# A selective state-space block on 8 cores: a new order of head, loop and tail, and half of one convolution on ScalarE and VectorE

## The chip, the cores and the metric

The kernel runs on the 8 cores of one Trainium2 chip, the same program on each. A core has five engines, each with its own in-order queue: PE (TensorE, matrix products and transposes into PSUM), VectorE (DVE in the rows), ScalarE (ACT), GpSimd (POOL, which here works in SBUF alone) and SyncE (SP, which issues transfers). They meet through semaphores. The metric is the device time of the slowest core, the median of several runs.

## The reference

For 4 sequences of 1024 tokens of width 256 (all in fp32):

```
xn = layernorm(x)
xc = silu(causal_conv4(xn) + conv_b)             # depthwise, 4 taps
delta = softplus(xc @ Wd.T + bd);  B = xc @ Wb.T;  C = xc @ Wc.T     # 16 states
h = exp(A * delta) * h + delta * xc * B          # a scan over the tokens, 256 x 16 states
y = sum over states (h * C)
gate = sigmoid(xn @ Wg.T + bg)
out = x + (y * gate) @ Wo.T + bo
        + xn @ int4_rounded(kernel) + bias + (xn @ a) @ b
```

## The kernel before

Each core makes the output of 512 tokens, "main" (T = 512, in TT = 4 tiles of 128 tokens, that is PAIRS = 2 pairs of tiles). The state that comes into them from the 512 tokens ahead ("prefix") is found without a scan, as a weighted sum over the prefix. The 256 channels lie as HALVES = 2 halves of 128 partitions. All order is written out by hand, one block per engine.

**Head.** VectorE and GpSimd make the layer norm, PE warms itself with 36 products of zeros (`keep_busy`, L870), transposes the normalised tokens (L744), and convolves half 0 of the channels by products with diagonal matrices of the taps (`convolve`, L757, bank 4 for the prefix and 5 for main). Half 1 is convolved by ScalarE (`last_taps`, L412) and VectorE (`convolve_main`, L583). ScalarE applies Silu (L421, L424). PE makes delta (`project_delta`, L772), which for main waits for all four `xc`; ScalarE applies Softplus. VectorE makes the four residual steps of the rounding of the 256x256 kernel (`quantise_residual`, L653 to L660), the running sums of the prefix (L673), `u` = delta * xc (L680), the rest of the rounding with the adapter's product added (`quantise_rest`, L664 to L667, result `Wff`), the copies of B and C (L690, L691), and the first four `ub` products (L610). PE makes the adapter's product (L881), B and C (L836), transposes `u` (L801) and makes B of the prefix (`project_bp`, L781).

**States.** For each state n: ScalarE makes the exponentials of both token blocks (`state_exps`, L442) three states ahead; GpSimd multiplies the prefix ones with u (L351) and makes `ub` = u * B by token (L362; one tile of four by ScalarE, L461); PE spreads B of the prefix over the partitions (`fill_b`, L789, always into bank 0) and turns `ub` back to channels (`turn_ub`, L815, a ring of banks 1 to 3); VectorE sums the state from the prefix (`start_state`, L601, reads bank 0) and scans (`scan`, L624), for both halves; PE turns the scanned states to tokens (`turn_states`, L847, banks 4 and 5), ScalarE multiplies them with C (`times_c`, L452), and PE adds them up in banks 6 and 7 (`sum_states`, L861). `fill_b(n+1)` may run once `start_state(n)` has read bank 0. The gate (`project_gate`, L823, two halves; its Tanh on ScalarE L468) is made in the iterations of states 0 and 1.

**Tail.** The scan of state 15 goes by two parts of the tokens. Its products with C are VectorE's, added at once to those of state 14 (L714). PE makes xn @ Wff for the four tiles (`linear`, L830) in the last two iterations, sums, VectorE applies the gate (`yg`, L724), PE adds the output projection onto the same banks (L929), VectorE adds x and the biases (`xb`, from GpSimd) (L731), and SyncE stores.

PE's order of the loop:

```
for n in range(STATE):
    fill_b(n + 1); turn_ub(n + 1, 1)
    project_gate(n)                   # n = 0, 1
    sum_states(n - 1, 0); sum_states(n - 1, 1)
    turn_states(n, 0); turn_states(n, 1)
    turn_ub(n + 2, 0)
```

Of the kernel before, what the change touches and what calls it, by code (L numbers as in the profile page):

```python
# [31 lines left out]
def build_program(L, D, STATE, TAPS, RANK):  # L32
# [6 lines left out]
    WARM_UPS = 36  # L39
# [29 lines left out]
    with ExitStack() as ctx:  # L69
# [70 lines left out]
        out_tile = lambda tt: banks[:, (3, 3, 0, 1)[tt], (tt == 1) * D:((tt == 1) + 1) * D]  # L140
# [126 lines left out]
        def _(sp):  # L267
            sp.dma_start(x_tok[:, PREFIX, 0:TT // 2], x_tiles[PREFIX][:, 0:TT // 2]).then_inc(x_loaded[PREFIX], 16)
            sp.dma_start(ident[:], ident_in).then_inc(ident_loaded, 16)
# [19 lines left out]
        def _(pool):  # L289
# [89 lines left out]
            pool.wait_ge(rest_loaded, 16 * 3)
# [3 lines left out]
                                    ALU.add).then_inc(xb_ready, 1)  # L383

        @block.scalar
        def _(act):
# [113 lines left out]
            for n in range(STATE):  # L500
# [11 lines left out]
        @block.vector
        def _(dve):
# [458 lines left out]
```

## Time and profile before

| | |
|---|---|
| median of 3 runs | 115.49 us (114.88 to 116.15) |
| the profiled execution | 116.2 us |
| its span on the slowest core, core 0 | 114.7 us |
| spans of the others | 112.0 to 114.5 us |
| busy on core 0: PE, DVE, ACT, POOL | 101.1, 89.2, 78.4, 76.4 us |

The span runs from the first to the last instruction of a core. A row of an engine "in order of time" gives the start in us from the start of the span, the time of the row's instructions from the first start to the last end, the engine, the source line, the operation, output and inputs, shapes, and how many (x4). In square brackets stands the idle time of the engine just before and what ended it. An fp32 product stands as two matrix instructions for wide operands, so counts there are double. Consecutive instructions of an engine overlap a little, so the distance of two starts is the better measure of what one costs.

### The profile page before, as it was taken

Reading aid. Unit: us, or ns where it says so; the run is one execution under the profiler, and the core shown is the slowest. Engines: PE = TensorE matmul, PEld = TensorE weight load, DVE = VectorE, ACT = ScalarE, POOL = GpSimd, SP = SyncE. Lnnn points to the kernel's source line nnn. Section 1 sums busy time; section 2 is a strip of 40 time slices with the busy share of each in tenths; the row PEclk is TensorE's granted clock in tenths of the full one; section 3 lists DMA queues with packets and bytes.
Section 4 is the critical chain, followed back from the end, with each engine's and each line's share of the span. In section 5 each row is a group of like instructions: output and inputs, shape, how many; then the busy total and the mean of one; then the engine's idle time right before and its main releaser. Section 6 shows DMA issues by size and latency. Waiting matters only on the chain.

```text
span 114.7 us, 2385 instructions; the slowest of 8 cores (112.0 to 114.7 us)
## 1 busy us (share of the span) xinstructions
PE 101.1 (88%) x612; PEld 75.2 (66%) x612; DVE 89.2 (78%) x168; ACT 78.4 (68%) x133; POOL 76.4 (67%) x101
## 2 busy tenths in 40 slices
PE   3999999999986889969988899889898988999880
PEld 1334546444686775738976788679687976987650
DVE  0458295996985898482999999999999999987450
ACT  0092437159696970999999999999999997550000
POOL 3064316761628699199999999999999999920000
PEclk9999999999995556999999999999999999999997
DMA  1999100000000000000000000000000000000014
GB/s 41 258 261 277 40 0 3 0 0 6 3 0 3 0 0 0 0 0 6 0 3 0 0 6 0 0 3 6 0 0 0 3 6 0 0 0 0 6 57 126
DMA packets 3756, 3.19 MB, mean 28 GB/s; under 512 B 912, under 2 KB 3600, under 8 KB 3744
## 3 DMA queue, kind: packets, MB, share of 16 engines
q1 hardware_dynamic: 2656, 2.23, 6.6%
q10 hardware_dynamic: 1088, 0.81, 2.6%
q8 instruction: 6, 0.10, 0.4%
q14 instruction: 6, 0.05, 0.1%
HBM read 2.51 MB, written 0.52 MB: 27 GB/s over the span
## 4 chain that ended last, share of the span: by engine, by line
PE 62%; issue 13%; ACT 13%; DVE 8%; POOL 0%; DVEq 0%; ACTq 0%; POOLq 0%
PE banks L861 14%; PE banks L847 11%; PE banks L870 10%; ACT hc_tok L452 9%; PE banks L757 6%; PE banks L815 4%; PE banks L789 3%; PE banks L929 3%; PE banks L830 3%; PE banks L823 3%; ACT exps L442 2%; PE banks L772 2%; DVE exps L601 2%; PE banks L744 2%; DVE u L680 1%
## 5 line engine op out<-in xcount | busy, mean ns | idle before, releaser
L351 POOL TENSOR_TENSOR exps<-exps,u 128x1024 f32<-128x1024 f32 (+1 forms) x18 | 38.4, 2137 | 7.3 <-ACT exps L442 7.2
L624 DVE TENSOR_TENSOR_SCAN hist<-exps,h,banks 128x512 f32<-128x512 f32 (+1 forms) x32 | 38.2, 1234 | 0.5 <-DVE exps L601 0.5
L442 ACT ACTIVATE exps<-steps,a_col 128x1024 f32<-128x1024 f32 x32 | 36.7, 1256 | 0.0
L601 DVE SCALAR_TENSOR_TENSOR exps<-exps,prefix_counts_sb,banks 128x512 f32<-128x512 f32 x32 | 22.6, 741 | 6.5 <-PE banks L789 5.7
L452 ACT ACTIVATE hc_tok<-banks,bc_tok 128x256 f32<-128x256 f32 x60 | 25.2, 599 | 2.8 <-PE banks L847 2.8
L861 PE MATMUL banks<-ident_sb,hc_tok 128*128 128x128 f32 x120 | 18.4, 279 | 5.8 <-ACT hc_tok L452 3.8
L362 POOL TENSOR_SCALAR ub_tok<-u_tok,bc_tok 128x256 f32<-128x256 f32 x47 | 22.0, 495 | 0.5 <-ACT u_tok L489 0.5
L815 PE MATMUL banks<-ident_sb,ub_tok 128*128 128x128 f32 x128 | 20.6, 291 | 0.0
L861 PEld LDWEIGHTS banks<-ident_sb,hc_tok 128*128 128x128 f32 x120 | 12.7, 140 | 11.7 <-issue 11.6
L847 PE MATMUL banks<-ident_sb,hist 128*128 128x128 f32 x128 | 17.0, 273 | 0.1
L815 PEld LDWEIGHTS banks<-ident_sb,ub_tok 128*128 128x128 f32 x128 | 16.5, 151 | 0.0
L847 PEld LDWEIGHTS banks<-ident_sb,hist 128*128 128x128 f32 x128 | 14.6, 141 | 1.5 <-issue 1.4
L870 PE MATMUL banks<-warm 128*128 128x512 bf16 x38 | 11.4, 468 | 1.7 <-POOL warm L299 1.7
L789 PE MATMUL banks<-ident_sb,bp_tok 128*128 128x128 f32 x64 | 10.6, 292 | 1.6 <-DVE bp_tok L695 0.9
L870 PEld LDWEIGHTS banks<-warm 128*128 128x128 bf16 x38 | 4.3, 115 | 7.9 <-issue 5.5
L789 PEld LDWEIGHTS banks<-ident_sb,bp_tok 128*128 128x128 f32 x64 | 7.9, 147 | 2.1 <-issue 2.1
L461 ACT ACTIVATE ub_tok<-u_tok,bc_tok 128x256 f32<-128x256 f32 x13 | 8.0, 619 | 0.1
L757 PE MATMUL banks<-xn,taps 128*128 128x512 f32 x16 | 7.4, 597 | 0.2 <-issue 0.2
L772 PE MATMUL banks<-xc,WdT 128*128 128x512 f32 x16 | 7.3, 598 | 0.0
L527 DVE BATCH_NORM_STATS2 stats<-x_tok 128x6 f32<-128x256 f32 x8 | 2.8, 410 | 4.3 <-DMA x_tok<-x 4.3
L772 PEld LDWEIGHTS banks<-xc,WdT 128*128 128x128 f32 x16 | 3.0, 190 | 3.7 <-issue 3.7
L395 ACT ACT_TABLE_LOAD x1 | 1.3, 1283 | 5.8 <-DMA cols_sb<-cols 5.8
(101 smaller groups left out, 105.9 us busy)
## 6 DMA issues: line engine op xcount, KB each, us to landing
x_tok<-x SPq DMA_DIRECT2D x2, 256.0 KB, 4.9
x_tok<-x ACTq DMA_DIRECT2D x2, 256.0 KB, 5.2
WdT<-wd_t SPq DMA_DIRECT2D x1, 256.0 KB, 7.8
kern_sb<-kern ACTq DMA_DIRECT2D x1, 256.0 KB, 9.1
bias_sb<-bias SPq DMA_DIRECT2D x1, 256.0 KB, 7.2
WgT<-wg_t SPq DMA_DIRECT2D x1, 256.0 KB, 7.5
WoT<-wo_t SPq DMA_DIRECT2D x1, 256.0 KB, 7.7
out<-xn_tok SPq DMA_DIRECT2D x1, 256.0 KB, 3.0
```

The costliest lines, as they stand in the source:

```text
L351: nc.gpsimd.tensor_tensor(eu, eu, u[:, PREFIX, halves], ALU.mult).then_inc(eu_ready, halves.stop - halves.start)
L362: ins = nc.gpsimd.tensor_scalar(ub_tok_slot(n)[:, tt], u_tok[:, tt], bc_tok[:, tt, n:n + 1], 0.0, ALU.mult, ALU.add)
L442: nc.scalar.activation(exps[:, n % EXPS, h].rearrange("p c t -> p (c t)"), steps[:, h].rearrange("p c t -> p (c t)"), ACT.Exp, scale=a_col ...
L452: ins = nc.scalar.activation(hc_tok[:, n % 2, tt], hT_ps[:, tt], ACT.Identity, scale=bc_tok[:, tt, STATE + n:STATE + n + 1])
L601: nc.vector.scalar_tensor_tensor(out=eu, in0=eu, scalar=prefix_counts[:], in1=b_ps, op0=ALU.mult, op1=ALU.mult, accum_out=h0[:, n, h:h + 1 ...
L624: nc.vector.tensor_tensor_scan(hist_slot(n)[:, h, tok], decays(n, h)[:, tok], ub_ps(i)[:, tok], start, ALU.mult, ALU.add).then_inc(scanned, 1)
L757: ins = nc.tensor.matmul(conv_ps(c), taps[:, k], conv_tokens(c, h, k), start=(k == 0), stop=(k == TAPS - 1))
L789: ins = nc.tensor.transpose(b_ps[:, tt * P:(tt + 1) * P], bp_tok[:, tt, n:n + 1].broadcast_to([P, P]), ident[:])
L815: ins = nc.tensor.transpose(ub_ps(i)[:, tt * P:(tt + 1) * P], ub_tok_slot(n)[:, tt, h * P:(h + 1) * P], ident[:])
L847: ins = nc.tensor.transpose(hT_ps[:, tt, h * P:(h + 1) * P], hist_slot(n)[:, h, tt * P:(tt + 1) * P], ident[:])
L861: ins = nc.tensor.matmul(y_ps(j)[:, h, t * P:(t + 1) * P], hc_tok[:, n % 2, 2 * j + t, h * P:(h + 1) * P], ident[:], is_transpose=True, st ...
L870: nc.tensor.matmul(banks[:, bank], warm[:, 0:P], warm[:], start=True, stop=True)
```

## The change

Head: 4 warm-up products fewer, into bank 7. The adapter's inputs (`low`) are loaded second on SyncE's queue, their product stands ahead of the first transposes, and ScalarE copies it (`ab_sb`) at once. The main convolution on PE covers only the first 256 tokens of half 0. For the later 256 (LATE), ScalarE makes the last tap into `late_acc`, VectorE adds three taps (behind `convolve_main`, ahead of `quantise_residual`), and the Silu goes in two parts. `quantise_rest` stands behind the first `ub` products, and the copy of the prefix's B is ScalarE's, ahead of the copies of `u_tok`.

States: gate(0) stands ahead of `turn_ub(1, 0)`, gate(1) ahead of the first `turn_states`. In the iterations of n = 13 and 14 PE makes `linear` of tiles 0 and 1 into bank 0, ScalarE copies them to SBUF, GpSimd adds them to `xb`; `fill_b(14)` and `fill_b(15)` wait for that copy and stand behind `turn_ub`.

Tail: the products of state 15 with C are ScalarE's, as for the other states; the order of PE is rewritten, and `linear` of tiles 2 and 3 stand between the last transposes and sums.

```diff
-    WARM_UPS = 36
+    WARM_UPS = 32
...
+    LATE = T // 2
...
+    COPIED = 2
+    FIRST_LINEAR = STATE - 1 - COPIED
...
-        out_tile = lambda tt: banks[:, (3, 3, 0, 1)[tt], (tt == 1) * D:((tt == 1) + 1) * D]
+        out_tile = lambda tt: banks[:, (0, 0, 3, 1)[tt], (tt == 1) * D:((tt == 1) + 1) * D]
+        linear_ps = banks[:, 0, 0:D]
...
+            sp.dma_start(low[:], low_in.rearrange("r (k d) -> r k d", k=2)).then_inc(low_loaded, 16)
...
+                                    ALU.add).then_inc(xb_link, 1)
+            for tt in range(COPIED):
+                pool.wait_ge(linear_copied, tt + 1)
+                pool.wait_ge(xb_link, 1)
+                nc.gpsimd.tensor_tensor(xb[:, tt], xb[:, tt], linear_sb[:, tt], ALU.add).then_inc(xb_ready, 1)
...
+            act.wait_ge(ab_done, 1)
+            nc.scalar.copy(ab_sb[:], ab_ps).then_inc(ab_copied, 1)
...
+                if c == MAIN and h == 0:
+                    act.wait_ge(conv_done, 2)
+                    nc.scalar.activation(xc[:, c, 0, 0:T - LATE], conv_ps(c)[:, 0:T - LATE], ACT.Silu,
+                                         bias=col(CONV_B, 0))
+                    act.wait_ge(late_done, 1)
+                    nc.scalar.activation(xc[:, c, 0, T - LATE:T], late_acc[:], ACT.Silu).then_inc(xc_ready, 1)
...
+            act.wait_ge(xt_ready[1], 1)
+            nc.scalar.activation(late_acc[:], xT_ps(MAIN, 0)[:, T - LATE:T], ACT.Identity, bias=col(CONV_B, 0),
+                                 scale=col(TAP + PAD, 0)).then_inc(late_last_tap, 1)
...
+            act.wait_ge(bp_done, 1)
+            nc.scalar.copy(bp_tok[:], bp_tok_ps).then_inc(bp_ready, 1)
...
+                if FIRST_LINEAR <= n < FIRST_LINEAR + COPIED:
+                    act.wait_ge(linear_done, n - FIRST_LINEAR + 1)
+                    nc.scalar.copy(linear_sb[:, n - FIRST_LINEAR], linear_ps).then_inc(linear_copied, 1)
+            times_c(STATE - 1, 0)
+            times_c(STATE - 1, 1)
...
+            dve.wait_ge(late_last_tap, 1)
+            for k in range(PAD):
+                s = PAD - k
+                ins = nc.vector.scalar_tensor_tensor(out=late_acc[:], in0=xT_ps(MAIN, 0)[:, T - LATE - s:T - s],
+                                                     scalar=col(TAP + k, 0), in1=late_acc[:],
+                                                     op0=ALU.mult, op1=ALU.add)
+                if k < PAD - 1:
+                    link(ins)
+                else:
+                    ins.then_inc(late_done, 1)
...
-            quantise_rest()
...
-            dve.wait_ge(bp_done, 1)
-            nc.vector.tensor_copy(bp_tok[:], bp_tok_ps).then_inc(bp_ready, 1)
-            dve.wait_ge(rest_loaded, 16 * 3)
+            quantise_rest()
...
-            n = STATE - 1
-            for j in range(PAIRS):
-                dve.wait_ge(summed, PAIRS * (n - 2) + j + 1)
-                dve.wait_ge(hc_ready, PAIRS * (n - 1) + j + 1)
-                dve.wait_ge(hist_turned, PAIRS * n + j + 1)
-                for tt in (2 * j, 2 * j + 1):
-                    ins = nc.vector.scalar_tensor_tensor(out=hc_tok[:, n % 2, tt], in0=hT_ps[:, tt],
-                                                         scalar=bc_tok[:, tt, STATE + n:STATE + n + 1],
-                                                         in1=hc_tok[:, (n - 1) % 2, tt],
-                                                         op0=ALU.mult, op1=ALU.add)
-                ins.then_inc(last_hc_ready, 1)
...
+                width = T if c == PREFIX else T - LATE
                 for k in range(TAPS):
-                    ins = nc.tensor.matmul(conv_ps(c), taps[:, k], conv_tokens(c, h, k),
+                    ins = nc.tensor.matmul(conv_ps(c)[:, 0:width], taps[:, k], conv_tokens(c, h, k)[:, 0:width],
...
+                if n > FIRST_LINEAR:
+                    pe.wait_ge(linear_copied, n - FIRST_LINEAR)
...
+            def linear(tt, into):
+                pe.wait_ge(wff_ready, 1)
                 for h in range(HALVES):
-                    nc.tensor.matmul(out_tile(2 * j + t), own_tokens(MAIN, h)[:, tok:tok + P], Wff[:, h],
-                                     start=(h == 0 and (j, t) != (0, 1)), stop=False)
+                    ins = nc.tensor.matmul(into, own_tokens(MAIN, h)[:, tt * P:(tt + 1) * P], Wff[:, h],
+                                           start=(h == 0), stop=(h == HALVES - 1 and tt < COPIED))
+                if tt < COPIED:
+                    ins.then_inc(linear_done, 1)
...
+            keep_busy(7, WARM_UPS)
...
+            project_gate(0)
             turn_ub(1, 0)
-            for n in range(STATE):
-                if n + 1 < STATE:
+            for n in range(STATE - 1):
+                if FIRST_LINEAR <= n:
+                    pe.wait_ge(h0_ready, HALVES * (n + 1))
+                    linear(n - FIRST_LINEAR, linear_ps)
+                    turn_ub(n + 1, 1)
+                    fill_b(n + 1)
+                else:
                     fill_b(n + 1)
                     turn_ub(n + 1, 1)
-                if n < HALVES:
-                    project_gate(n)
-                if 0 < n < STATE - 1:
+                if n == 0:
+                    project_gate(1)
+                if n > 0:
                     for j in range(PAIRS):
                         sum_states(n - 1, j)
                 for j in range(PAIRS):
                     turn_states(n, j)
-                    if n == STATE - 1 and j == 0:
-                        linear(0, 1)
-                if n == STATE - 1:
-                    linear(1, 0)
-                    linear(1, 1)
                 if n + 2 < STATE:
                     turn_ub(n + 2, 0)
-                if n == STATE - 2:
-                    pe.wait_ge(wff_ready, 1)
-                    pe.wait_ge(scanned, HALVES * (STATE - 1))
-                    linear(0, 0)
-            for j in range(PAIRS):
-                sum_states(STATE - 1, j)
+            pe.wait_ge(scanned, HALVES * (STATE - 1))
+            linear(2, out_tile(2))
+            turn_states(STATE - 1, 0)
+            sum_states(STATE - 2, 0)
+            sum_states(STATE - 2, 1)
+            sum_states(STATE - 1, 0)
+            turn_states(STATE - 1, 1)
+            linear(3, out_tile(3))
             pe.wait_ge(wo_loaded, 16)
-            for j in range(PAIRS):
-                pe.wait_ge(yg_ready, j + 1)
-                for t in range(2):
-                    tok = (2 * j + t) * P
-                    for h in range(HALVES):
-                        ins = nc.tensor.matmul(out_tile(2 * j + t), yg[:, h, tok:tok + P], WoT[:, h],
-                                               start=False, stop=(h == HALVES - 1 and (j, t) != (0, 0)))
-                    if j == 1 or t == 1:
-                        ins.then_inc(out_done, 1)
+            sum_states(STATE - 1, 1)
```

PE's queue around the first fills, before (L789 `fill_b`, L815 `turn_ub`, L823 gate, L847 `turn_states`, L861 `sum_states`):

```order
L781 MATMUL banks<-WbcT,xc 128x16 x8
L789 MATMUL banks<-ident_sb,bp_tok 128x128 x4
L815 MATMUL banks<-ident_sb,ub_tok 128x128 x12
L789 MATMUL banks<-ident_sb,bp_tok 128x128 x4
L815 MATMUL banks<-ident_sb,ub_tok 128x128 x4
L823 MATMUL banks<-xn,WgT 128x512 x2
L847 MATMUL banks<-ident_sb,hist 128x128 x8
L815 MATMUL banks<-ident_sb,ub_tok 128x128 x4
L789 MATMUL banks<-ident_sb,bp_tok 128x128 x4
L815 MATMUL banks<-ident_sb,ub_tok 128x128 x4
L823 MATMUL banks<-xn,WgT 128x512 x2
L861 MATMUL banks<-ident_sb,hc_tok 128x128 x8
```

The same place in the changed kernel (L820 `fill_b`, L846 `turn_ub`, L854 gate, L880 `turn_states`, L891 `sum_states`):

```order
L810 MATMUL banks<-WbcT,xc 128x16 x8
L820 MATMUL banks<-ident_sb,bp_tok 128x128 x4
L846 MATMUL banks<-ident_sb,ub_tok 128x128 x8
L854 MATMUL banks<-xn,WgT 128x512 x2
L846 MATMUL banks<-ident_sb,ub_tok 128x128 x4
L820 MATMUL banks<-ident_sb,bp_tok 128x128 x4
L846 MATMUL banks<-ident_sb,ub_tok 128x128 x4
L854 MATMUL banks<-xn,WgT 128x512 x2
L880 MATMUL banks<-ident_sb,hist 128x128 x8
L846 MATMUL banks<-ident_sb,ub_tok 128x128 x4
L820 MATMUL banks<-ident_sb,bp_tok 128x128 x4
L846 MATMUL banks<-ident_sb,ub_tok 128x128 x4
```

Gate(0) has moved from behind the second fill to ahead of it, and gate(1) from behind the third fill to ahead of it.

PE's queue from the fill of state 14 to the end, before (L830 `linear`, L929 the output projection):

```order
L789 MATMUL banks<-ident_sb,bp_tok 128x128 x4
L815 MATMUL banks<-ident_sb,ub_tok 128x128 x4
L861 MATMUL banks<-ident_sb,hc_tok 128x128 x8
L847 MATMUL banks<-ident_sb,hist 128x128 x8
L830 MATMUL banks<-Wff,xn 128x256 x2
L847 MATMUL banks<-ident_sb,hist 128x128 x4
L830 MATMUL banks<-Wff,xn 128x256 x2
L847 MATMUL banks<-ident_sb,hist 128x128 x4
L830 MATMUL banks<-Wff,xn 128x256 x4
L861 MATMUL banks<-ident_sb,hc_tok 128x128 x8
L929 MATMUL banks<-WoT,yg 128x256 x8
```

In the changed kernel, from the fill of state 15 on (L861 is `linear` here, L891 `sum_states`, L880 `turn_states`, L962 the output projection):

```order
L861 MATMUL banks<-Wff,xn 128x256 x2
L846 MATMUL banks<-ident_sb,ub_tok 128x128 x4
L820 MATMUL banks<-ident_sb,bp_tok 128x128 x4
L891 MATMUL banks<-ident_sb,hc_tok 128x128 x8
L880 MATMUL banks<-ident_sb,hist 128x128 x8
L861 MATMUL banks<-Wff,xn 128x256 x2
L880 MATMUL banks<-ident_sb,hist 128x128 x4
L891 MATMUL banks<-ident_sb,hc_tok 128x128 x12
L880 MATMUL banks<-ident_sb,hist 128x128 x4
L861 MATMUL banks<-Wff,xn 128x256 x2
L891 MATMUL banks<-ident_sb,hc_tok 128x128 x4
L962 MATMUL banks<-WoT,yg 128x256 x8
```

A `linear` pair has come in ahead of each of the last two fills, and the sum over state 15 has become two sums of four, one per pair of tiles.

## Rows read from the trace of the kernel before

**Rows 1.** Clock of the cores: span, mean granted TensorE clock.

```profile
core 0: 114.7 us, clock 0.949
...
core 4: 112.0 us, clock 0.970
```

**Rows 2.** Stretches of core 0: from:to length, busy (x) by engine, PEclk, DMA.

```profile
30.00:34.90 4.90, 4.59 (x41) 4.38 (x39) 4.41 (x10) 4.25 (x5) 1.78 (x2) 0.99 0.00 2
34.90:45.00 10.10, 8.47 (x30) 6.44 (x30) 8.20 (x16) 6.54 (x9) 8.54 (x11) 0.50 0.00 1
45.00:50.00 5.00, 4.72 (x28) 3.11 (x27) 3.09 (x7) 4.36 (x8) 2.40 (x4) 1.00 0.00 0
```

**Rows 3.** PE in order of time, core 0, in the head.

```profile
1.73 10.76 PE L870 MATMUL banks<-warm 128*128 128x512 bf16 x36 [1.73 <-POOL warm L299]
...
18.67 1.12 PE L881 MATMUL banks<-low_sb 16*128 16x256 f32 x4
...
21.54 3.60 PE L757 MATMUL banks<-xn,taps 128*128 128x512 f32 x8
...
33.20 1.97 PE L781 MATMUL banks<-WbcT,xc 128*128 128x16 f32 x16
```

**Rows 4.** ScalarE in order of time, in the head.

```profile
25.24 0.69 ACT L421 ACTIVATE xc<-banks,cols_sb 128x512 f32<-128x512 f32 x1 [0.76 <-PE banks L757]
...
35.46 1.07 ACT L489 COPY u_tok<-banks 128x512 f32<-128x512 f32 x2 [0.79 <-DVE ub_tok L610]
```

**Rows 5.** VectorE in order of time, in the head.

```profile
23.20 0.74 DVE L653 SCALAR_TENSOR_TENSOR q_res<-q_hi,sc,kern_sb 128x512 f32<-128x512 f32 x1
24.05 1.57 DVE L655 SCALAR_TENSOR_TENSOR q_res<-q_hi,sc,q_res 128x512 f32<-128x512 f32 x1
...
28.19 2.33 DVE L673 TENSOR_TENSOR_SCAN steps<-prefix_delta,banks 128x511 f32<-128x511 f32 x2 [0.79 <-ACT prefix_delta L429]
30.43 1.50 DVE L680 TENSOR_TENSOR u<-steps,xc 128x512 f32<-128x512 f32 x2
```

**Rows 6.** PE in order of time, the first fills, `ub` groups and gates.

```profile
36.11 1.08 PE L789 MATMUL banks<-ident_sb,bp_tok 128*128 128x128 f32 x4 [0.94 <-DVE bp_tok L695]
36.99 2.77 PE L815 MATMUL banks<-ident_sb,ub_tok 128*128 128x128 f32 x12
40.45 1.09 PE L789 MATMUL banks<-ident_sb,bp_tok 128*128 128x128 f32 x4 [0.69 <-DVE exps L601]
...
42.18 3.31 PE L823 MATMUL banks<-xn,WgT 128*128 128x512 f32 x4
...
47.51 1.88 PE L823 MATMUL banks<-xn,WgT 128*128 128x512 f32 x4
```

**Rows 7.** VectorE in order of time: starts of states 3, 14, 15, and the tail.

```profile
53.63 0.75 DVE L601 SCALAR_TENSOR_TENSOR exps<-exps,prefix_counts_sb,banks 128x512 f32<-128x512 f32 x1 [2.43 <-PE banks L789]
...
95.53 0.75 DVE L601 SCALAR_TENSOR_TENSOR exps<-exps,prefix_counts_sb,banks 128x512 f32<-128x512 f32 x1
...
99.46 0.75 DVE L601 SCALAR_TENSOR_TENSOR exps<-exps,prefix_counts_sb,banks 128x512 f32<-128x512 f32 x1
...
103.79 1.64 DVE L714 SCALAR_TENSOR_TENSOR hc_tok<-banks,bc_tok,hc_tok 128x256 f32<-128x256 f32 x4
```

**Rows 8.** GpSimd in order of time, in the head.

```profile
23.42 1.66 POOL L345 TENSOR_TENSOR q_lo<-q_val,q_hi 128x512 f32<-128x512 f32 x1 [0.21 <-POOL q_val L342]
```

**Rows 9.** PE in order of time, around the fill of state 14, and the tail.

```profile
94.32 0.60 PE L815 MATMUL banks<-ident_sb,ub_tok 128*128 128x128 f32 x4
94.76 0.60 PE L789 MATMUL banks<-ident_sb,bp_tok 128*128 128x128 f32 x4
...
104.27 1.89 PE L830 MATMUL banks<-Wff,xn 128*128 128x256 f32 x8
...
107.55 3.69 PE L929 MATMUL banks<-WoT,yg 128*128 128x256 f32 x16 [0.51 <-DVE yg L724]
```

**Rows 10.** ScalarE in order of time, products with C of state 12.

```profile
94.93 1.83 ACT L452 ACTIVATE hc_tok<-banks,bc_tok 128x256 f32<-128x256 f32 x4
```

More of the change, by code:

```diff
@@ L102, in build_program @@
         conv_acc = sb("conv_acc", [P, 2, T])
+        late_acc = sb("late_acc", [P, LATE])
         gate_t = sb("gate_t", [P, HALVES, T])
@@ L119, in build_program @@
         xb = sb("xb", [P, TT, D])
+        linear_sb = sb("linear_sb", [P, COPIED, D])
         y_out = xn_tok[:, MAIN]
@@ L154, in build_program @@
         ident_loaded = sem("ident_loaded")
+        low_loaded = sem("low_loaded")
         wd_loaded = sem("wd_loaded")
@@ L181, in build_program @@
         conv_done_dve = sem("conv_done_dve")
+        late_last_tap = sem("late_last_tap")
+        late_done = sem("late_done")
         xc_ready = sem("xc_ready")
@@ L213, in build_program @@
         bias_summed = sem("bias_summed")
+        xb_link = sem("xb_link")
         xb_ready = sem("xb_ready")
+        linear_done = sem("linear_done")
+        linear_copied = sem("linear_copied")
         q_link = sem("q_link")
@@ L378, in _ @@
                 times_u(n)
[L379 removed]
+            pool.wait_ge(rest_loaded, 16 * 2)
             nc.gpsimd.tensor_tensor(bias[:, 0], bias[:, 0], bias[:, 1], ALU.add).then_inc(bias_summed, 1)
@@ L872, in _ @@
             pe.wait_ge(warm_set, 1)
-            keep_busy(6, WARM_UPS)
-            pe.wait_ge(ident_loaded, 16)
-            transposes(PREFIX)
-            keep_busy(6, 2)
-            convolve(PREFIX, 0)
-            transposes(MAIN)
-            pe.wait_ge(rest_loaded, 16 * 3)
+            keep_busy(7, WARM_UPS)
+            pe.wait_ge(low_loaded, 16)
             for h in range(HALVES):
@@ L883, in _ @@
             ins.then_inc(ab_done, 1)
+            pe.wait_ge(ident_loaded, 16)
+            transposes(PREFIX)
+            keep_busy(7, 2)
+            convolve(PREFIX, 0)
+            transposes(MAIN)
             pe.wait_ge(wd_loaded, 16)
@@ L909, in _, with project_out @@
                     turn_states(n, j)
-                    if n == STATE - 1 and j == 0:
-                        linear(0, 1)
-                if n == STATE - 1:
-                    linear(1, 0)
-                    linear(1, 1)
                 if n + 2 < STATE:
                     turn_ub(n + 2, 0)
-                if n == STATE - 2:
-                    pe.wait_ge(wff_ready, 1)
-                    pe.wait_ge(scanned, HALVES * (STATE - 1))
-                    linear(0, 0)
-            for j in range(PAIRS):
-                sum_states(STATE - 1, j)
-            pe.wait_ge(wo_loaded, 16)
-            for j in range(PAIRS):
-                pe.wait_ge(yg_ready, j + 1)
-                for t in range(2):
-                    tok = (2 * j + t) * P
-                    for h in range(HALVES):
-                        ins = nc.tensor.matmul(out_tile(2 * j + t), yg[:, h, tok:tok + P], WoT[:, h],
-                                               start=False, stop=(h == HALVES - 1 and (j, t) != (0, 0)))
-                    if j == 1 or t == 1:
-                        ins.then_inc(out_done, 1)
+            pe.wait_ge(scanned, HALVES * (STATE - 1))
[6 more added lines that the diff above has]
+            linear(3, out_tile(3))
+            pe.wait_ge(wo_loaded, 16)
+            sum_states(STATE - 1, 1)
+            def project_out(tt):
+                pe.wait_ge(yg_ready, tt // 2 + 1)
+                for h in range(HALVES):
+                    ins = nc.tensor.matmul(out_tile(tt), yg[:, h, tt * P:(tt + 1) * P], WoT[:, h],
+                                           start=(h == 0 and tt == 0), stop=(h == HALVES - 1 and tt != 0))
+                if tt > 0:
+                    ins.then_inc(out_done, 1)
+            for tt in range(TT):
+                project_out(tt)
     return nc
```

19 lines of the change are left out of this document (6 added, 13 removed).

## The prediction

> **What bounds the kernel now.** I read the clock of all cores first, then the engine table by stretches of time, then each engine in order of time. All times below are those of core 0, the slowest, unless another core is named; its span is 114.7 us, the profiled execution took 116.2, and the median of the runs shown is 115.49, so 1.5 us lie around the span and the profile is 0.7 above the median.
>
> The rows show three stages. In the head (to about 36 us) PE, ScalarE and VectorE hand results to one another. From `fill_b(0)` at 36.11 the states run one after the other. What counts there is the start of each state on VectorE, L601: state 3 starts at 53.63 and state 15 at 99.46 [rows 7], twelve states in 45.8 us, so 3.82 us each. States 0 to 2, however, take 53.63 − 36.11 = 17.5 us from `fill_b(0)` on, where three states at the later pace and the first fill would take about 13. The reader should see why in [rows 2, 6]: TensorE was granted half of its clock (1.2 GHz) from about 35 to 45 us, and the two gate products, 3.31 us at the low level and 1.88 at the full one, stand ahead of fills for which VectorE waits (2.43 us before state 3 [rows 7]). Core 4, whose low stretch was shorter, ends 2.7 us earlier than core 0 with a mean clock of 0.970 against 0.949 [rows 1]. The tail, from state 15 to the end of the output products (L929, 107.55 + 3.69), is 11.8 us [rows 7, 9].
>
> **The change, part by part.**
>
> *Head on PE.* Four warm-up products fewer give 0.9 to 1.2 us (four of 36 in 10.76 us; the later ones are quicker), and the adapter product (L881, 1.12 us) now stands ahead of the first transposes instead of behind the second [rows 3]. ScalarE's copy of it stands ahead of its copy of the prefix half. The first convolution starts about 0.2 us later, the first delta product about 0.3 earlier. The main convolution has half the columns: 3.60 us [rows 3] becomes about 1.8.
>
> *Who pays for it.* ScalarE makes the last tap of the later 256 tokens, VectorE three more taps of 128x256. VectorE's nearest row is L714, 1.64 us for four, 0.41 each [rows 7]; with the hand-over between dependent ones (0.11, L653 to L655 being 0.85 apart for a 0.74 us operation [rows 5]) I take 0.55 each, 1.6 in all (bounds 1.2 and 2.2). They start where L653 started, 23.2 plus the 0.2 of above, and end at 25.0. The late Silu then ends near 25.5, against 25.24 + 0.69 = 25.9 before [rows 4]. So ScalarE and PE gain 0.4, not 1.8. Behind the taps VectorE has its four residual operations; before they took from 23.20 to about 27.4, because L655 took 1.57 us while GpSimd ran L345 (23.42 to 25.08) [rows 5, 8]; its neighbour L653 took 0.74. After, they begin when L345 is done: four at 0.85, 28.4. The prefix sum (L673) started at 28.19 and `u` (L680) ended at 31.93 [rows 5]; both come about 0.1 to 0.2 later. The gain of the shorter convolution therefore does not reach `u`.
>
> By the Trainium skill's page "SBUF — State Buffer", section "Who interferes with whom", a VectorE instruction with two inputs in SBUF blocks with a GpSimd instruction that reads SBUF, one with a single SBUF input does not; by that, the late taps (one input in PSUM) run free and L655 falls to about 0.75, as taken here. Were L655 still 1.57, `u` and all behind it would be 0.8 later.
>
> *From `u` to the first fill.* `quantise_rest` (L664 to L667, behind L680 in VectorE's queue) leaves the path of B, C and the first `ub` products; it lies after them in VectorE's wait for the first fill. But PE's products for B of the prefix (L781) still end at 35.2, since they follow the transposes of `u` [rows 3]. ScalarE now makes the 128x64 copy; with both hand-overs I take 0.5 us (0.3 to 0.8), so `fill_b(0)` starts at 35.7, 0.4 earlier. ScalarE stands in that wait with the two `u_tok` copies behind it, which begin at 35.5 as before (35.46 [rows 4]).
>
> *Gate products.* PE now has no idle time from `fill_b(0)` on: fill 0.9, two `ub` groups 1.8 (12 transposes took 2.77 [rows 6]), then gate(0) at 38.4, whose input `u_tok` is there at 36.5 [rows 4]. Before, PE waited 0.69 us ahead of L789 at 40.45, then worked without a gap, and the clock rose at 45.0 [rows 2, 6]; its fall, about 35, came after the short products and the wait ahead of `fill_b(0)`. That fall I expect again. With unbroken work from 35.7 instead of 40.45 the same lag puts the rise at 40.3; the other end is 45.0, as before. I take 41.7. Then gate(0) ends at 41.8, `ub` and `fill_b(1)` at 0.44 each (L815 to L789 is 0.44 apart [rows 9]) end at 42.7, state 1 starts at 42.8 (1.1 later than before). `ub`, gate(1) with 1.8, the transposes of state 0 with 0.9, `ub` and `fill_b(2)` follow: state 2 starts at 46.7. Gate(1) no longer stands ahead of `fill_b(3)`, and ScalarE's gate comes ahead of it too, so state 3 follows after VectorE's own work for a state, 3.7 to 3.8 us, at 50.5: 3.1 us earlier than 53.63.
>
> By the Trainium skill's page "TensorE: Matmul & The Clock Gate", section "What's actually happening", the throttled state is the default and activity releases it; the rows agree as far as the rise at 45.0 came in unbroken work.
>
> *States 3 to 13* keep their code and their pace; nothing is added.
>
> *States 14 and 15.* Two `linear` products go through bank 0, which the next fill needs, so PE's in-order queue waits for ScalarE's copy (L539 of the changed kernel). That copy stands behind the four products with C of the state before. In the times of before, `fill_b(14)` (L789) began at 94.76 and state 14 at 95.53, while ScalarE's four products began at 94.93 [rows 7, 9, 10]. They are issued 0.36 us apart, so the copy issues at 96.4; it takes 0.36 to 0.78 (the issue distance, and the last of four that end 1.83 us after the first began). I take 0.6: fill from 97.0 to 97.5, state 14 at 97.8, a loss of 2.3 us (2.05 to 2.6). All of PE's queue waits with it, the sums and the transposes of state 13 among them. The second copy (0.44 us behind the four products of state 13) comes when ScalarE has no exponentials left; VectorE waits some 0.4 us more (0.2 to 0.9). State 15 starts 2.7 later.
>
> *Tail.* Before, the output products began at 107.55, 8.1 us after state 15, and 3.8 after the scans (L714 starts at 103.79 [rows 7]): VectorE's products with C, then PE's last four `linear` products (L830, 1.89) and the sum [rows 9]. After, behind the last scan: transposes 0.44 with 0.2 ahead, hand-over 0.27, ScalarE's pair 0.85, hand-over 0.1, sum 0.44: 2.4 us. One `linear` product lies under ScalarE's pair. The tail returns 1.4 (0.8 to 1.8). The output products (L929, 3.69), the additions and the store stay. GpSimd's two additions lie 8 us ahead of their use; if late they would cost their own length, some 0.7 each.
>
> Sum: −3.1 + 2.7 − 1.4 = −1.8 us. Span 112.9, profiled execution 114.4, median 115.49 − 1.8 = **113.7**.
>
> **Rivals.**
>
> *The clock rises no sooner than before* (45.0). Then `fill_b(1)` ends at 43.4, gate(1) is half at the low level and ends at 46.4, state 2 starts at 48.1 and state 3 at 52.0: a gain of 1.6 instead of 3.1, and 115.2 in all. For it: on core 0 the low level lasted 10 us, through work without a gap from 40.45 on [rows 2, 6]; against: until then PE had waited twice, 0.94 and 0.69 us [rows 6], which it does not after.
>
> *The linear copies cost more than the tail returns (slower).* Place: `linear_copied` ahead of `fill_b(14)` and `fill_b(15)`. If both waits cost 2.3 and the tail returns 0.8, the end is 3.8 later; with the gain of 3.1 that is +0.7, 116.2, and with the low clock as well +2.2, 117.7. It decides as soon as waits minus return exceed the gain at the start. For it: four engines' hand-overs in a row; against: ScalarE has no exponentials left after state 12's iteration, so nothing but C's products and the copy keeps it.
>
> *The copies are covered.* If ScalarE runs ahead of PE by 2 us at state 13, the fill waits only for the product: 0.9 instead of 2.3, or the clock rises at 40.3 (state 3 at 49.7, 0.8 more). Either gives 112.3 to 112.9. The shorter convolution reaching `u` after all would give 0.8 more and belongs here. Against: ScalarE's row is late by itself [rows 10].
>
> **How the numbers follow.** Forecast 0.50 (113.1 to 114.5 by its bounds), clock no sooner 0.22 (115.2), copies covered 0.17 (112.3 to 112.9), slower 0.11 (116.2 to 117.7). A change of 1%, 114.3 to 116.6, is about what the measurement of this kernel can tell. Faster by over 1%: 0.42 of the forecast's 0.50, the covered case's 0.17 and 0.03 of the clock's, 0.62. Slower by over 1%: 0.07 of the slower rival and 0.01 beyond, 0.08. Within: 0.30. The range 112.3 to 115.8 leaves out the slower rival and some hundredths below.
>
> **What would show it.** Right: `u` ends near 32.0, `fill_b(0)` starts near 35.7, the low clock ends by 42 on all cores, state 3 starts near 50.5; VectorE idles some 2.3 us ahead of state 14, released by PE's fill; output products begin some 6.7 us after state 15. Wrong: a low stretch as long as before, no wait ahead of state 14, or two waits of equal length. The forecast falls altogether if the pace of 3.82 us changes, since twelve states multiply it.

## The result, and the profile after

The changed kernel takes 114.74 us in the median (114.56 to 115.92), the kernel before beside it 115.81 (114.88 to 116.32); the ratio is 0.9917 [0.989, 0.9944]. The gain is real but 0.8%, where 1.6% were forecast (113.7). The profiled execution took 115.52 us, 116.2 before.

Clock and span of the cores, answering to [rows 1]:

```profile
core 0: 113.0 us, clock 0.965
...
core 4: 112.9 us, clock 0.970
core 5: 114.0 us, clock 0.954
```

Before, the spans lay between 112.0 and 114.7 us, five of them at 113.6 to 113.8. Now seven lie at 112.9 to 113.2 and one at 114.0. Core 0 gained 1.7 us, core 7 0.8 (from 113.8), and core 4 lost 0.9. In eleven of the fourteen executions no core was above 113.3, and they took 114.56 to 114.85; in the other three one core, with a mean clock of 0.954 or 0.955, stood at 114.0 to 114.4.

I follow core 0, since the rows of before are core 0's. First the stretches of time on it, cut where the clock changes (columns as in [rows 2]):

```profile
31.50:33.40 1.90, 1.49 (x14) 1.52 (x15) 1.06 (x5) 1.84 (x2) 0.95 (x1) 1.00 0.04 9
33.40:40.20 6.80, 6.35 (x26) 5.49 (x26) 5.54 (x10) 4.25 (x8) 3.46 (x5) 0.50 0.00 0
40.20:50.00 9.80, 9.03 (x62) 6.98 (x61) 8.90 (x15) 9.80 (x16) 9.80 (x12) 1.00 0.01 2
```

The low level (1.2 GHz) lasts 6.8 us, not 10.1 as in [rows 2], and it begins 1.5 us sooner. PE in order of time on core 0, to be held against [rows 3, 6, 9]:

```profile
20.86 1.89 PE L786 MATMUL banks<-xn,taps 128*128 128x256 f32 x8
...
31.91 1.06 PE L832 MATMUL banks<-ident_sb,u 128*128 128x128 f32 x8 [1.25 <-DVE u L722]
32.81 2.89 PE L810 MATMUL banks<-WbcT,xc 128*128 128x16 f32 x16
36.16 1.08 PE L820 MATMUL banks<-ident_sb,bp_tok 128*128 128x128 f32 x4 [0.45 <-ACT bp_tok L512]
...
38.74 2.63 PE L854 MATMUL banks<-xn,WgT 128*128 128x512 f32 x4
...
41.64 0.60 PE L820 MATMUL banks<-ident_sb,bp_tok 128*128 128x128 f32 x4
...
42.51 1.88 PE L854 MATMUL banks<-xn,WgT 128*128 128x512 f32 x4
...
91.63 1.03 PE L861 MATMUL banks<-Wff,xn 128*128 128x256 f32 x4
...
94.05 0.62 PE L820 MATMUL banks<-ident_sb,bp_tok 128*128 128x128 f32 x4 [0.95 <-ACT linear_sb L539]
...
106.09 3.62 PE L962 MATMUL banks<-WoT,yg 128*128 128x256 f32 x16
```

The main convolution is half as long, but PE then waits 1.25 us for `u` ahead of L832 (0.31 before), and the products for B of the prefix (L810) take 2.89 us where [rows 3] has 1.97, the later part of them at the low level. The gates stand ahead of the fills that they used to delay. Ahead of the fill of state 14, PE waits for ScalarE's copy. The output products begin 6.96 us after state 15 (99.13 below), 8.09 before.

VectorE on core 0, answering to [rows 5, 7]; the starts of states 1, 2, 3, 13, 14 and 15 are rows of L632:

```profile
22.85 1.65 DVE L677 SCALAR_TENSOR_TENSOR late_acc<-banks,cols_sb,late_acc 128x256 f32<-128x256 f32 x3
24.42 0.74 DVE L695 SCALAR_TENSOR_TENSOR q_res<-q_hi,sc,kern_sb 128x512 f32<-128x512 f32 x1
25.27 0.75 DVE L697 SCALAR_TENSOR_TENSOR q_res<-q_hi,sc,q_res 128x512 f32<-128x512 f32 x1
...
28.04 2.33 DVE L715 TENSOR_TENSOR_SCAN steps<-prefix_delta,banks 128x511 f32<-128x511 f32 x2 [0.24 <-DVE q_val L702]
30.29 1.27 DVE L722 TENSOR_TENSOR u<-steps,xc 128x512 f32<-128x512 f32 x2
...
42.41 0.75 DVE L632 SCALAR_TENSOR_TENSOR exps<-exps,prefix_counts_sb,banks 128x512 f32<-128x512 f32 x1 [0.55 <-PE banks L820]
...
46.32 0.75 DVE L632 SCALAR_TENSOR_TENSOR exps<-exps,prefix_counts_sb,banks 128x512 f32<-128x512 f32 x1
...
50.47 0.75 DVE L632 SCALAR_TENSOR_TENSOR exps<-exps,prefix_counts_sb,banks 128x512 f32<-128x512 f32 x1 [0.37 <-PE banks L820]
...
88.48 0.75 DVE L632 SCALAR_TENSOR_TENSOR exps<-exps,prefix_counts_sb,banks 128x512 f32<-128x512 f32 x1
...
94.85 0.75 DVE L632 SCALAR_TENSOR_TENSOR exps<-exps,prefix_counts_sb,banks 128x512 f32<-128x512 f32 x1 [2.58 <-PE banks L820]
...
99.13 0.75 DVE L632 SCALAR_TENSOR_TENSOR exps<-exps,prefix_counts_sb,banks 128x512 f32<-128x512 f32 x1 [0.49 <-PE banks L820]
...
109.82 0.42 DVE L759 TENSOR_TENSOR xn_tok<-banks,xb 128x256 f32<-128x256 f32 x1 [0.44 <-PE banks L962]
```

The start of state 13 and the last addition before, on core 0:

```profile
91.61 0.75 DVE L601 SCALAR_TENSOR_TENSOR exps<-exps,prefix_counts_sb,banks 128x512 f32<-128x512 f32 x1
...
111.35 0.42 DVE L731 TENSOR_TENSOR xn_tok<-banks,xb 128x256 f32<-128x256 f32 x1 [0.44 <-PE banks L929]
```

ScalarE on core 0, answering to [rows 4, 10], from the copy of the prefix's B to the two copies of `linear` (L539):

```profile
35.80 0.21 ACT L512 COPY bp_tok<-banks 128x64 f32<-128x64 f32 x1 [2.46 <-PE banks L810]
35.91 1.08 ACT L515 COPY u_tok<-banks 128x512 f32<-128x512 f32 x2
...
91.82 1.82 ACT L475 ACTIVATE hc_tok<-banks,bc_tok 128x256 f32<-128x256 f32 x4
93.25 0.66 ACT L539 COPY linear_sb<-banks 128x256 f32<-128x256 f32 x1
...
97.81 0.37 ACT L539 COPY linear_sb<-banks 128x256 f32<-128x256 f32 x1 [0.16 <-PE banks L861]
```

So on core 0: `fill_b(0)` stays (36.11, now 36.16), state 3 comes 3.16 us sooner, states 14 and 15 give 2.80 back (a step of 6.37 from state 13 at 88.48, then 4.28, where 3.92 and 3.93 stood), and state 15 to the last addition takes 10.69 instead of 11.89, 1.20 less. That is −3.16 + 2.80 − 1.20 = −1.56, and the end of the span another −0.17.

The other cores did not start where core 0 did. On all eight cores `fill_b(0)` stood at 35.06 to 36.11 before (median 35.65) and stands at 36.12 to 36.18 now, with core 5 at 37.83; state 3 began at 51.81 to 53.63 (median 52.88) and begins at 50.44 to 50.85, core 5 at 52.14. The median core thus gains 2.4 at state 3, not 3.16, and −2.4 + 2.8 − 1.2 is the 0.8 us by which the median span shrank (113.75 to 113.0). On core 5 the clock fell at about 31.8, while PE waited; the stretch that followed and its PE rows:

```profile
31.80:42.00 10.20, 9.34 (x38) 8.38 (x39) 6.21 (x15) 4.91 (x9) 4.43 (x5) 0.50 0.01 2
```

```profile
32.21 1.94 PE L832 MATMUL banks<-ident_sb,u 128*128 128x128 f32 x8 [2.56 <-DVE u L722]
33.95 3.44 PE L810 MATMUL banks<-WbcT,xc 128*128 128x16 f32 x16
37.83 1.09 PE L820 MATMUL banks<-ident_sb,bp_tok 128*128 128x128 f32 x4 [0.45 <-ACT bp_tok L512]
```

### The profile page after: what moved, and what is told of

The parts are those of the page before. It is cut to its first block, busy times and chain, and to the rows that moved or that the text cites. A ratio compares the mean times of both kernels' runs of the same rounds, so it can differ in the third digit from the quotient of the medians.

```text
span 114.0 us, 2422 instructions; the slowest of 8 cores (112.9 to 114.0 us)
## 1 busy us (share of the span) xinstructions
PE 98.6 (86%) x616; PEld 76.0 (67%) x616; DVE 88.7 (78%) x166; ACT 81.3 (71%) x142; POOL 77.9 (68%) x103
## 4 chain that ended last, share of the span: by engine, by line
PE 47%; ACT 15%; issue 13%; DVE 12%; DMA 8%; SPq 1%; ACTq 1%; DVEq 1%
PE banks L891 13%; ACT hc_tok L475 11%; PE banks L880 10%; DMA x_tok<-x 8%; PE banks L846 5%; PE banks L854 4%; PE banks L820 4%; PE banks L801 3%; PE banks L962 3%; PE banks L810 3%; DVE conv_acc L614 2%; DVE hist L655 2%; PE banks L832 2%; DVE conv_acc L587 2%; DVE late_acc L677 1%
## 5 line engine op out<-in xcount | busy, mean ns | idle before, releaser
L362 POOL TENSOR_TENSOR exps<-exps,u 128x1024 f32<-128x1024 f32 (+1 forms) x18 | 38.5, 2143 | 3.3 <-ACT exps L465 3.3
L655 DVE TENSOR_TENSOR_SCAN hist<-exps,h,banks 128x512 f32<-128x512 f32 (+1 forms) x32 | 38.2, 1232 | 0.5 <-DVE exps L632 0.5
L475 ACT ACTIVATE hc_tok<-banks,bc_tok 128x256 f32<-128x256 f32 x64 | 26.6, 572 | 6.2 <-PE banks L880 6.2
L632 DVE SCALAR_TENSOR_TENSOR exps<-exps,prefix_counts_sb,banks 128x512 f32<-128x512 f32 x32 | 22.6, 742 | 6.8 <-PE banks L820 6.1
L891 PE MATMUL banks<-ident_sb,hc_tok 128*128 128x128 f32 x128 | 19.4, 278 | 5.4 <-ACT hc_tok L475 3.5
L891 PEld LDWEIGHTS banks<-ident_sb,hc_tok 128*128 128x128 f32 x128 | 13.6, 140 | 10.8 <-issue 10.6
L846 PE MATMUL banks<-ident_sb,ub_tok 128*128 128x128 f32 x128 | 19.9, 282 | 0.0
L880 PE MATMUL banks<-ident_sb,hist 128*128 128x128 f32 x128 | 17.0, 273 | 0.1
L846 PEld LDWEIGHTS banks<-ident_sb,ub_tok 128*128 128x128 f32 x128 | 15.8, 146 | 0.9 <-issue 0.8
L880 PEld LDWEIGHTS banks<-ident_sb,hist 128*128 128x128 f32 x128 | 14.5, 140 | 1.1 <-issue 1.1
L820 PE MATMUL banks<-ident_sb,bp_tok 128*128 128x128 f32 x64 | 10.1, 283 | 1.5 <-ACT linear_sb L539 0.9
L900 PE MATMUL banks<-warm 128*128 128x512 bf16 x34 | 9.0, 426 | 1.7 <-POOL warm L310 1.7
L820 PEld LDWEIGHTS banks<-ident_sb,bp_tok 128*128 128x128 f32 x64 | 7.6, 142 | 2.0 <-issue 2.0
L900 PEld LDWEIGHTS banks<-warm 128*128 128x128 bf16 x34 | 3.6, 108 | 6.3 <-issue 3.5
L786 PE MATMUL banks<-xn,taps 128*128 128x512 f32 (+1 forms) x16 | 5.7, 490 | 0.2 <-issue 0.2
```

The lines of the kernel that those rows point to most:

```text
L362: nc.gpsimd.tensor_tensor(eu, eu, u[:, PREFIX, halves], ALU.mult).then_inc(eu_ready, halves.stop - halves.start)
L475: ins = nc.scalar.activation(hc_tok[:, n % 2, tt], hT_ps[:, tt], ACT.Identity, scale=bc_tok[:, tt, STATE + n:STATE + n + 1])
L632: nc.vector.scalar_tensor_tensor(out=eu, in0=eu, scalar=prefix_counts[:], in1=b_ps, op0=ALU.mult, op1=ALU.mult, accum_out=h0[:, n, h:h + 1 ...
L655: nc.vector.tensor_tensor_scan(hist_slot(n)[:, h, tok], decays(n, h)[:, tok], ub_ps(i)[:, tok], start, ALU.mult, ALU.add).then_inc(scanned, 1)
L820: ins = nc.tensor.transpose(b_ps[:, tt * P:(tt + 1) * P], bp_tok[:, tt, n:n + 1].broadcast_to([P, P]), ident[:])
L846: ins = nc.tensor.transpose(ub_ps(i)[:, tt * P:(tt + 1) * P], ub_tok_slot(n)[:, tt, h * P:(h + 1) * P], ident[:])
```

## Experiments

The theory after the result: the two gates moved ahead are the gain (about 3 us); the copies of `linear` cost more at states 14 and 15 than the tail returns; the new head returns nothing, because PE's products for the prefix's B wait for `u` and then run at the low clock. Gates alone, old tail, B first and whole convolution ran beside the kernel before at 115.75 us, the other three beside it at 115.59.

**Gates alone**, the kernel before with this edit:

```diff
             turn_ub(0, 1)
+            project_gate(0)
             turn_ub(1, 0)
...
-                if n < HALVES:
-                    project_gate(n)
+                if n == 0:
+                    project_gate(1)
```

> The kernel before with the two gate products alone moved ahead of the second fill and of the first transposes of states. Theory (the gain at the start is the order of the gates): state 3 starts near 50.5 us on the slowest core, low clock for about 7 us instead of 10, nothing lost at states 14 and 15, so 113.3 us, 2 to 2.5 us below the kernel before. Rival (the head's other parts make the gain possible): 115 us or more, state 3 not before 52.

Measured 112.71 us (112.51 to 112.84), ratio 0.9743 [0.9717, 0.9769], 0.6 below the expected time. State 3 began at 48.49 to 50.70 on the eight cores, and the low clock lasted 3.4 us on core 0 (35.1 to 38.5) and 6.8 on core 1 (34.8 to 41.6). On core 1, the latest, VectorE no longer waits ahead of state 3, where it waited 2.43 us in [rows 7]:

```profile
50.70 0.72 DVE L601 SCALAR_TENSOR_TENSOR exps<-exps,prefix_counts_sb,banks 128x512 f32<-128x512 f32 x1
```

The two moved calls alone are worth 3.0 us, nearly three times what the whole change is worth, and need nothing of the new head.

**Old tail**: the changed kernel with states 14 and 15 and the tail of before (no `linear_sb`, no wait of PE for it, VectorE's products with C for state 15):

```diff
-                if n > FIRST_LINEAR:
-                    pe.wait_ge(linear_copied, n - FIRST_LINEAR)
...
-                if FIRST_LINEAR <= n < FIRST_LINEAR + COPIED:
-                    act.wait_ge(linear_done, n - FIRST_LINEAR + 1)
-                    nc.scalar.copy(linear_sb[:, n - FIRST_LINEAR], linear_ps).then_inc(linear_copied, 1)
...
```

> The changed kernel with states 14 and 15 and the tail as before (no copies in the loop, VectorE makes the last products with C). Theory (two waits cost 2.8 us, the new tail returns 1.2): 1.6 us below the changed kernel, 113.1 us, state 14 starts without idle time on VectorE, and within 0.4 us of the gates alone, as the head brings nothing by itself. Rival (the new tail is worth its price, the wait at state 14 only moves idle time that lay elsewhere): 114.5 us or more.

Measured 113.12 (112.97 to 114.23), ratio 0.98 [0.9759, 0.9841], as expected. VectorE on core 0, the starts of states 13 and 14 (L617 here):

```profile
88.41 0.75 DVE L617 SCALAR_TENSOR_TENSOR exps<-exps,prefix_counts_sb,banks 128x512 f32<-128x512 f32 x1
...
92.34 0.75 DVE L617 SCALAR_TENSOR_TENSOR exps<-exps,prefix_counts_sb,banks 128x512 f32<-128x512 f32 x1
```

The step is 3.93 again instead of 6.37. Copies and new tail together cost 114.74 − 113.12 = 1.6 us. Against the gates alone this kernel differs by the head, which therefore costs 0.4 (113.12 − 112.71) rather than returning anything.

**Gates back**: the changed kernel with gate(0) and gate(1) where they were, in the iterations n = 0 and 1.

> The changed kernel with the two gate products back where they stood before. Theory (the parts add up: head +0.4 us, gates -3.0, states 14, 15 and tail +1.6): 117.6 us, state 3 near 53.6 us. Rival (the head has its own gain, hidden by the early gates): 116 us or less.

Measured 117.66 (117.56 to 118.0, four executions, no interval), 2.1 above its kernel before and as expected. The parts add up: 0.4 for the head and 1.6 for copies and tail make 2.0. The clock rose at 38.7 to 40.4 on four cores (spans 113.1 to 113.9) and at 44.1 to 45.1 on the other four (115.1 to 116.2): with the gates behind the fills the long low stretch comes about on some cores, and it is these that set the time.

**B of the prefix first**: the changed kernel with PE's `project_bp()` ahead of `turn_u()`, so that these products run while VectorE still works on `u`.

```diff
-            turn_u()
             project_bp()
+            turn_u()
```

> The changed kernel with PE's products for B of the prefix ahead of the transposes of u, in PE's idle time before u. Theory (the first fill waits for these products, which run at the low clock behind u): first fill near 34 instead of 36.15 us, state 3 1.3 to 1.8 us earlier, 113.3 us. Rival (VectorE's rest of the rounding, which ends near 36.9, or the u products set the start): first fill earlier but state 3 within 0.4 us, 114.5 us.

Measured 113.35 (113.04 to 113.54), ratio 0.9796 [0.9769, 0.9824]. PE on core 1:

```profile
31.06 1.94 PE L810 MATMUL banks<-WbcT,xc 128*128 128x16 f32 x16
32.85 1.07 PE L832 MATMUL banks<-ident_sb,u 128*128 128x128 f32 x8
34.14 0.62 PE L820 MATMUL banks<-ident_sb,bp_tok 128*128 128x128 f32 x4 [0.22 <-ACT bp_tok L512]
```

PE's wait for `u` is gone, `fill_b(0)` starts at 33.05 to 34.14, state 3 at 48.33 to 49.41, and the low clock lasts 3.4 us on six cores and never comes on cores 1 and 6. So the order of `turn_u` and `project_bp` is what kept ScalarE's copy from bringing the first fill forward. The fill comes 2 to 3 us earlier, but state 0 starts at 36.07 to 37.17, where seven cores of the changed kernel had 37.4: VectorE's rest of the rounding stands ahead of it. The remainder of the 1.7 us that state 3 gains on the median core comes between states 0 and 3, together with the shorter low clock.

**Whole convolution**: the changed kernel with all 512 tokens of the main convolution on PE and no taps on ScalarE and VectorE (`width = T`).

> The changed kernel with the whole main convolution of half 0 on PE again, no late taps. Theory (VectorE's late taps and residual steps eat what PE saves): u ends within 0.4 us of the changed kernel's, 114.5 to 115.0 us, and no core with its clock low as early as 32 us, as PE has less idle time. Rival (the shorter convolution is what carries the gain): 115.5 us or more.

Measured 114.51 (113.75 to 114.64), ratio 0.9877 [0.9839, 0.9915], within the expected range and 0.2 below the changed kernel, with overlapping runs. `u` ended at 30.6 to 31.6, 0.6 us sooner on the median core than with the halved convolution; no change beyond 0.4 was expected, so that part missed. The earliest fall of the clock came at 33.2, none as early as core 5's 31.8 in the changed kernel. PE in the head of core 0:

```profile
31.40 1.06 PE L813 MATMUL banks<-ident_sb,u 128*128 128x128 f32 x8 [0.30 <-DVE u L703]
...
34.92 0.62 PE L801 MATMUL banks<-ident_sb,bp_tok 128*128 128x128 f32 x4 [0.77 <-ACT bp_tok L503]
```

The wait for `u` is 0.30 again, and the clock never falls on cores 0, 5 and 7, whose first fill starts at 34.9 to 35.0; the cores where it falls before the fill have it at 35.9, and core 6, where it falls at 35.5, at 34.5. With the same wait of 0.30 it thus falls on four cores at 33.2 to 34.2 and on three not at all, so PE's wait for `u` does not decide it alone. The halved convolution saves PE 1.7 us in a place where PE then waits for VectorE, and the three taps stand in VectorE's queue ahead of `u`.

**Copy early**: the changed kernel with each `linear` one transposition ahead on PE and ScalarE's copy ahead of the products with C.

```diff
             for n in range(STATE):
+                if FIRST_LINEAR <= n < FIRST_LINEAR + COPIED:
+                    act.wait_ge(linear_done, n - FIRST_LINEAR + 1)
+                    nc.scalar.copy(linear_sb[:, n - FIRST_LINEAR], linear_ps).then_inc(linear_copied, 1)
                 if n > 0:
                     times_c(n - 1, 0)
...
```

> The changed kernel with each linear product of the loop made on PE ahead of the transposes of the state before, and ScalarE's copy of it ahead of the products with C instead of behind them; everything else stays. Theory (state 14 waits because the copy stands behind four products with C, not because of the linear product): state 14 starts near 4.6 us after state 13 instead of 6.4, both steps together 9.4 instead of 10.65 us, so 113.5 us. Rival (the wait comes from PE's product and the hand-overs): within 0.4 us of the changed kernel, 114.5 us.

Measured 114.59 (114.33 to 116.0), ratio 0.9932 [0.9891, 0.9972]: no faster than the changed kernel, and 1.1 above what was expected; the rival named beforehand (114.5) came about. PE and VectorE on core 0, around state 14:

```profile
90.33 1.03 PE L861 MATMUL banks<-Wff,xn 128*128 128x256 f32 x4
91.19 1.04 PE L880 MATMUL banks<-ident_sb,hist 128*128 128x128 f32 x8
...
92.94 0.60 PE L820 MATMUL banks<-ident_sb,bp_tok 128*128 128x128 f32 x4
...
95.39 1.10 PE L861 MATMUL banks<-Wff,xn 128*128 128x256 f32 x4 [0.69 <-DVE exps L632]
...
98.08 0.60 PE L820 MATMUL banks<-ident_sb,bp_tok 128*128 128x128 f32 x4
```

```profile
93.71 0.75 DVE L632 SCALAR_TENSOR_TENSOR exps<-exps,prefix_counts_sb,banks 128x512 f32<-128x512 f32 x1 [1.44 <-PE banks L820]
...
98.85 0.75 DVE L632 SCALAR_TENSOR_TENSOR exps<-exps,prefix_counts_sb,banks 128x512 f32<-128x512 f32 x1 [1.35 <-PE banks L820]
```

The copy now starts at 91.81 instead of 93.25, and state 14 comes 1.1 sooner. But the fill no longer waits for the copy: it stands behind the transposes and the `ub` groups (1.75 us from L880 to L820) that now follow the `linear` product in PE's queue. The second product can't start before VectorE has read state 14's fill from bank 0, so state 15 has a wait of 1.35 us, where the changed kernel had 0.49. The two steps sum to 10.37 us against 10.65. The place of the copy alone is therefore not the cost. What remains in both orders is that product, copy and fill share bank 0 and follow one another between two uses by VectorE; no run put the product into another bank, so that the bank is the cause is argued, not shown.

**Combined**: the kernel before with the gates ahead, `project_bp()` ahead of `turn_u()`, ScalarE's copy of B, and the rest of the rounding behind the first `ub` products.

> The kernel before with the gates moved, PE's products for B of the prefix ahead of the transposes of u, ScalarE's copy of them and the rest of the rounding behind the u products; full convolution on PE, tail as before. Theory (the two gains of the start add up): first fill near 34 us, state 3 near 49 us at the latest, 111.4 us. Rival (VectorE's rest of the rounding ahead of state 0 sets the start): state 0 not before 36.5 us, 112.4 us.

Measured 113.61 (112.56 to 114.31), ratio 0.9798 [0.9664, 0.9933]; expected 111.4. VectorE on core 0:

```profile
36.46 0.88 DVE L669 SCALAR_TENSOR_TENSOR Wff<-q_val,sc,ab_sb 128x512 f32<-128x512 f32 x1 [0.17 <-DVE q_val L667]
37.26 0.73 DVE L603 SCALAR_TENSOR_TENSOR exps<-exps,prefix_counts_sb,banks 128x512 f32<-128x512 f32 x1
```

The first fill starts at 34.23 there, but state 0 only at 37.26: the rounding fills the time in which VectorE would have waited, and then sets the start itself. Here the rival that was named beforehand came about. Three of its four executions also took 2.5 to 3.0 us more than their longest span (the profiled one 113.55 and 111.0), where the changed kernel has 1.5 to 1.6 around its span; the cause of that was not followed up. The fourth had 1.6 and took 112.56, near the 112.4 of the rival. The gates alone have the lowest median, 2.0 us below the changed kernel; by their longest spans (110.9 to 111.3, combined 111.0 to 111.3) the two are level.

## Why the prediction was wrong, point by point

- *`u` ends near 32.0*: 31.56 on core 0, 31.56 to 32.34 on all. The taps took 1.65 us (1.6 forecast) and L697, the former L655, 0.75 instead of 1.57, so that the shorter convolution did not reach `u`: right. The way there was another: the first convolution starts 0.35 us sooner on core 0 (13.62 instead of 13.97) where 0.2 later was forecast. On the median core `u` is 0.3 later than before.
- *`fill_b(0)` at 35.7, 0.4 earlier*: **this step failed.** It stayed at 36.16 on core 0 and is 0.5 later on the median core. The working put the end of the products for B at 35.2, as before, and expected the clock's fall "about 35" again. They end at 35.7: they start 0.39 us sooner but take 2.89 us instead of 1.97, because the clock now falls at 33.4 on this core, in the middle of them. The copy saves 0.5 us behind them (a wait of 0.45 instead of 0.94), and the three come to nothing. The working also read the fall as coming after the wait ahead of `fill_b(0)`; in the rows that wait lies at 35.17 to 36.11, behind the fall. What sets the moment of the fall stays open. The whole head costs 0.4 us in the runs.
- *Clock*: a rise at 41.7 was taken; it came at 40.2 on core 0, at 40.3 to 41.9 on six others and at 42.0 on core 5, so that the low clock ended by 42 everywhere. On core 0 states 1 to 3 start at 42.41, 46.32 and 50.47, where 42.8, 46.7 and 50.5 were forecast. That state 3 came out to 0.03 us is luck in part: the fill was 0.46 later than forecast, the rise 1.5 sooner. From the first fill to state 3 it is 14.31 us, 17.52 before; 14.8 were forecast. The rival of a rise at 45.0 came about on no core; core 5 has a low stretch as long as before because its clock fell at 31.8, and it sets the profiled execution's time.
- *States 3 to 13*: 38.0 us in both.
- *States 14 and 15*: 2.45 and 0.35 more, 2.3 and 0.4 forecast. The reason, ScalarE's copy behind four products with C, is the row that releases the fill (L539, 0.95).
- *Tail*: 1.2 returned where 1.4 was forecast, from state 15 to the last addition. Copies and tail cost 1.6 in the runs, where the sum had 1.3.
- *Sum*: −1.8 on core 0, measured −1.7. **The second step that failed** is the next line, "median 115.49 − 1.8". The terms were core 0's, at 114.7 us in an execution 0.7 above the median; in the executions of the kernel before that ran beside the experiments the slowest core stood at 113.4 to 114.6 and the fastest at 110.1 to 112.9. An execution of 114.4 follows from the sum, and the median is 114.74; taking the 1.8 from the median instead brought in 0.7 of the miss of 1.0. Of the other 0.3, core 0 itself gives 0.1, and 0.2 are that in most executions the slowest core stands at 113.1 to 113.3, not at core 0's 113.0. The forecast took the 0.7 for something that would stay. It was the spread of the cores, 2.7 us between cores 0 and 4: 1.05 of it stand already in the warm-up products (L870, 10.76 us on core 0 [rows 3], 9.71 on core 4) and again in the first fill (36.11 and 35.06), 0.8 arise between that fill and the last addition, where the low clock lasts 10.1 us on core 0 and 6.8 on core 4, and 0.9 lie behind the last addition. After the change the spans of an execution lie within 0.8 us, but for one core in three of the fourteen.

## What to carry to other kernels

Where cores do the same work but differ by several microseconds, work the sum out for the median core as well as for the slowest: what the slowest loses may be the very thing that the others never had. Before taking an operation off an engine, look whether that engine already waits there for what the helper's queue produces; here it did, and the halved convolution returned nothing. And test a bundle of edits one by one: here two moved calls are worth 3 us, and the rest gives 2 back.

## What was unexpected of the hardware

The granted clock fell while PE's records left little idle time: on core 0 of the kernel before PE was busy in 4.59 of the last 4.90 us at the full level [rows 2], most of that with products 16 or 32 columns wide and with transposes. The low stretches lasted 3.4 us (six cores of the kernel with B first), 6.8 (seven cores of the changed kernel) and 10.2 (its core 5), and one order of instructions gave different lengths on different cores.

VectorE's slow residual operation is not gone, it moves with GpSimd. On core 0 of the changed kernel L695 to L702 all take 0.74 or 0.75 us; on core 5 two of them do not, L695 begun while GpSimd ran L356 and L702 begun while it ran L379. VectorE and GpSimd on core 5:

```profile
23.41 1.23 DVE L695 SCALAR_TENSOR_TENSOR q_res<-q_hi,sc,kern_sb 128x512 f32<-128x512 f32 x1
...
26.52 1.57 DVE L702 SCALAR_TENSOR_TENSOR q_val<-q_res,sc,q_val 128x512 f32<-128x512 f32 x1
```

```profile
22.82 1.27 POOL L356 TENSOR_TENSOR q_lo<-q_val,q_hi 128x512 f32<-128x512 f32 x1 [0.21 <-POOL q_val L353]
26.23 2.99 POOL L379 TENSOR_TENSOR u<-prefix_delta,xc 128x512 f32<-128x512 f32 x2 [2.15 <-ACT prefix_delta L452]
```

This is what the Trainium skill's page "SBUF — State Buffer", section "Who interferes with whom", says of instructions with two inputs in SBUF beside a GpSimd instruction that reads SBUF, and the trace agrees: the late taps, with one input in PSUM, took 1.65 us for three on both cores, though L356 began in the midst of them, and on core 0 L702 (27.04) began 0.2 us ahead of L379 and took its 0.75.
